# A wait of the second sampling product and the order of ScalarE's copies in a fused deformable-convolution and attention kernel

## What was changed

Two places are edited. On ACT's list the second group's two `magnitude` instructions are placed ahead of `windows(1)` and of `weights(2)`, and the two `keep_offsets` of that group follow `weights(2)`. On PE the wait of `sample(1)` for `off_done` is at 1 in place of 4. Everything else is as it was, and no instruction is added or taken away.

```diff
@@ ACT's list
             weights(1)
             sampled(0)
+            magnitude(1, 0)
             windows(1)
-            magnitude(1, 0)
+            magnitude(1, 1)
+            weights(2)
             keep_offsets(1, 0)
-            weights(2)
-            magnitude(1, 1)
             keep_offsets(1, 1)
             for n in range(1, PAIRS):
                 sampled(n)
@@ sample(n) on PE
                 if n == 1:
-                    pe.wait_ge(s["off_done"], G * HALVES)
+                    pe.wait_ge(s["off_done"], 1)
```

## The computation

```python
offset = lax.conv_general_dilated(x, w_off, ...) + b_off
off = offset.reshape(B, KK, 2, Ho, Wo)
dy, dx = off[:, :, 0], off[:, :, 1]
y = base_y + dy;  xc = base_x + dx
y0 = floor(y); x0 = floor(xc); wy = y - y0; wx = xc - x0
sampled = v00*(1-wy)*(1-wx) + v01*(1-wy)*wx + v10*wy*(1-wx) + v11*wy*wx
out = einsum('bckhw,ock->bohw', sampled, w_dcn)
x = x + out
...
t = t + attention(layer_norm(t)); t = t + experts(layer_norm(t))
```

## Where the time went without the edit

| | us |
|---|---|
| median of 3 runs | 85.15 (84.97 to 85.53) |
| the profiled execution | 85.11 |
| its span in the trace | 83.3 |
| PE busy | 74.9 (90% of the span) |
| DVE busy | 44.5 (53%) |
| ACT busy | 38.7 (46%) |
| POOL busy | 1.7 (2%) |

### Its profile

One profiled execution on the slowest core, in us unless ns is written; L12 is line 12 of the kernel. 1 busy time (PEld: TensorE's weight loads), 2 busy tenths in 40 slices (PEclk: granted clock), 3 DMA queues, 4 the chain that ended last, 5 costly groups with the idle time before them and its releaser, 6 DMA issues.

```text
span 83.3 us, 2342 instructions
## 1 busy us (share of the span) xinstructions
PE 74.9 (90%) x980; PEld 59.9 (72%) x980; DVE 44.5 (53%) x136; ACT 38.7 (46%) x100; POOL 1.7 (2%) x9
## 2 busy tenths in 40 slices
PE   4999999999359999999999899999989998989950
PEld 4869988988248885878657788978764686677830
DVE  0177569997259996565435623526366235543120
ACT  4212369198958484794515254250342128244110
POOL 7000000000000000000000000000000000000000
PEclk9999999999995699999999999999999999999999
DMA  1899999100000000000000000000000000000004
GB/s 6 299 295 423 413 386 340 35 0 0 0 0 8 0 4 8 0 12 0 8 0 0 0 0 8 0 0 0 0 0 8 0 0 0 0 0 0 0 19 131
DMA packets 2033, 5.00 MB, mean 60 GB/s; under 512 B 452, under 2 KB 1252, under 8 KB 1892
## 3 DMA queue, kind: packets, MB, share of 16 engines
q1 hardware_dynamic: 1732, 4.36, 14.5%
q10 hardware_dynamic: 288, 0.46, 1.5%
HBM read 4.56 MB, written 0.26 MB: 58 GB/s over the span
## 4 chain that ended last, share of the span: by engine, by line
PE 71%; ACT 12%; DVE 6%; DMA 4%; issue 2%; DVEq 0%
PE bank L817 8%; PE bank L795 8%; PE bank L761 7%; PE bank L917 6%; PE bank L907 5%; PE bank L748 5%; DMA x_in<-in_x 4%; PE bank L945 3%; PE bank L837 3%; PE bank L886 3%; PE bank L925 3%; ACT wts L582 3%; ACT gn_t L574 3%; PE bank L953 2%; ACT hat L563 2%
## 5 line engine op out<-in xcount | busy, mean ns | idle before, releaser
L322 DVE TENSOR_TENSOR hats<-hat 128x576 f32<-128x576 f32 x16 | 11.2, 748 | 0.1
L795 PE MATMUL bank<-table,hats 128*128 128x128 f32 x72 | 10.4, 294 | 0.0
L582 ACT COPY wts<-bank 128x384 f32<-128x384 f32 x24 | 10.1, 491 | 0.6 <-PE bank L795 0.3
L817 PE MATMUL bank<-wts,gn_t 64*32 64x96 f32 x384 | 7.8, 261 | 2.2 <-ACT off_t L569 2.2
L795 PEld LDWEIGHTS bank<-table,hats 128*128 128x128 f32 x72 | 8.5, 150 | 1.2 <-DVE hats L322 0.3
L817 PEld LDWEIGHTS bank<-wts,gn_t 64*32 64x32 f32 x384 | 5.9, 113 | 3.8 <-ACT off_t L569 2.5
L761 PE MATMUL bank<-gn_pad,w_off 128*72 128x128 f32 x72 | 8.6, 273 | 0.0
L761 PEld LDWEIGHTS bank<-gn_pad,w_off 128*72 128x72 f32 x72 | 7.9, 144 | 0.5 <-DVE gn_pad L275 0.5
L588 ACT COPY samp<-bank 96x384 f32<-96x384 f32 x8 | 3.8, 476 | 5.9 <-PE bank L817 5.9
L743 PE MATMUL bank<-warm 128*128 128x256 f32 x14 | 4.9, 527 | 1.1 <-POOL warm L231 1.1
L331 DVE COPY samp<-bank 96x384 f32<-96x384 f32 x8 | 4.4, 549 | 2.3 <-PE bank L817 2.3
(11 more groups left out here) (118 smaller groups left out, 115.2 us busy)
## 6 DMA issues: line engine op xcount, KB each, us to landing
v_d<-in_v_d SPq DMA_DIRECT2D x1, 2048.0 KB, 10.2
q_t<-in_q_t SPq DMA_DIRECT2D x1, 512.0 KB, 5.5
w<-in_w SPq DMA_DIRECT2D x2, 256.0 KB, 8.4
table<-in_table SPq DMA_DIRECT2D x1, 436.5 KB, 5.1
w_off<-in_w_off ACTq DMA_DIRECT2D x1, 324.0 KB
x_in<-in_x SPq DMA_DIRECT2D x2, 128.0 KB, 3.8
table<-in_table SPq DMA_DIRECT2D x1, 172.0 KB, 3.6
gate_w<-in_gate_w SPq DMA_DIRECT2D x1, 128.0 KB, 9.1
```

Source lines behind the costliest of these rows:

```text
L322: dve.tensor_tensor(hats[:, n % HB, :, h * WP:(h + 1) * WP].rearrange("p k (r q) -> p k r q", r=WR), v[:, :, 0:WR].unsqueeze(3).broadcast_ ...
L582: act.copy(wts[:, n % 2, i * KS * P:(i + 1) * KS * P], ring[i][:, 0:KS * P]).then_inc(s["evac"], 1)
L795: mm = pe.transpose(ring[ky][:, kx * P:(kx + 1) * P], hats[:, n % HB, ky * KS + kx, :], ident)
L817: mm = pe.matmul(smp_ps[(2 * n + h) % 3][ky * C:(ky + 1) * C, 0:KS * P] .rearrange("p (k t) -> p k t", k=KS)[:, :, cols], gn_t[g][rows, ch ...
```

## Expected

PE was taken to set the time, DVE's chain only 0.44 us behind. 0.56 + 0.19 + 0.38 = 1.13 us off 85.11 gave 83.98, stated as 84.0; range of 8 in 10, 83.5 to 84.75.

## Timing with the edit

Run time went down by 0.94%.

The changed kernel takes 84.51 us in the median of 21 executions (83.8 to 85.36), the kernel before 85.44 us (84.48 to 86.4, 21 executions). The ratio is 0.9906, with a 95% interval of 0.9884 to 0.9927: a gain of 0.80 us, between 0.62 and 0.99. That is inside the range given, under the 1.13 us of the forecast, and just short of the 1% from which the chances counted it as faster; the interval lies on both sides of that bound. The changed kernel is faster beyond the interval, by about 0.9% where 1.35% was forecast. The median of 84.51 itself is 0.5 over the forecast of 84.0 and lies in the band that the prediction gave to its rival "only part arrives" (84.3 to 84.8). Part of that distance is the kernel before: 85.44 here, where the first three executions had given 85.15.

The account below looks back on a forecast made before the run.

Parts of the forecast that it names:

- only part arrives: Rival: fourth offset copy on ACT slips, DVE's 0.56 shrinks to nearly nothing; 84.3 to 84.8 us, chance 0.20.
- the estimate from the Trainium skill: ACT steps priced from that page, 0.69 an absolute value, 0.41 a copy: last offset copy at 23.97, time 84.2.
- The one unknown step, from `sampled(0)` to the absolute value: On ACT, taken as one copy's step, 0.37 us, so magnitude(1,0) starts at 19.71.
- a pair of offset copies that ends after 24.0: Sign on ACT that the prediction is wrong; the pair was expected to end near 23.7.
- The waits ahead of `sample(2)`, `transposes(4)` and `contract(0)`: On PE, short waits of about 0.5, 0.5 and 0.8 us for DVE's samp, hats and samp replace the 2.22.
- 0.56 + 0.19 + 0.38 = 1.13: Forecast gain at contract(0) on PE, from 31.37 to 30.24: DVE's earlier chain, sampled(3)'s wait, and DVE becoming last to arrive.
- 0.19 for the wait at `sampled(3)`: On DVE, sampled(3) waited 0.19 us for sample(3); that wait goes.
- 0.38 for what PE's chain was behind DVE's: At contract(0), 31.37 less DVE's end at 30.93 and a handover of 0.06; DVE becomes the last to arrive.
- DVE's 0.56: DVE's chain starts 0.56 us earlier, sampled(0) at 24.08 in place of 24.64.
- The case of a slow clock in another place: Rival: several short PE waits drop the clock from about 28.4 on, over contract(0) to center; 85.3 to 85.7, chance 0.06.
- The case of PE alone as the bound: Rival: PE's hole and slow clock both won, 1.7 + 1.4 = 3.1 us; 81.7 to 83.0, within the 0.08 for more than forecast.

Follow-up runs that it names:

- order_only: Changed kernel with only ACT's new order; PE's sample(1) still waits for off_done 4. 84.45 us, ratio 0.9886 to the kernel before.
- wait_only: Kernel before with only PE's wait of sample(1) set to off_done 1, ACT's order as before. 84.96 us, ratio 0.9956.
- before_again: The kernel before, unchanged, run again for a second trace. 85.66 us, ratio 1.003.
- late_test: Changed kernel with DVE's two reductions over the offsets and the count moved behind the products of image 4. 83.54 us, ratio 0.9806 to the kernel before.
- contract_early: late_test with decide and sampled(3) ahead of image 6's products, image 7's products behind x1_sum(0), sampled(4) behind the norm's scale. 82.49 us, ratio 0.9647 to the kernel before.
- the second timing: The changed kernel timed again, unaltered, beside its two halves. 84.45 us, ratio 0.9888 to the kernel before.
- before_filled_wide: Kernel before with five dummy matmuls of 256 columns in PE's idle time ahead of sample(1). 85.1 us, ratio 0.9973.
- warm6: Changed kernel with six instead of seven warm-up products. 84.66 us, ratio 0.9924 to the kernel before.

## Afterwards

### Why the prediction was right, and what was mis-sized

**ACT.** Measured from `sampled(0)` on ACT, the last offset copy was expected to end 4.37 us behind (23.71 - 19.34) and ended 4.35 behind (24.38 - 20.03). The steps read from neighbouring rows held to 0.1 us, and the estimate from the Trainium skill ("ScalarE: Activation LUTs", "What ACT_TABLE_LOAD costs"), 4.63 (23.97 - 19.34), was 0.28 too long; the trace decides. The one unknown step, from `sampled(0)` to the absolute value, was 0.37 as assumed. One of the stated signs of being wrong, a pair of offset copies that ends after 24.0, is met by the letter (24.38), and `contract(0)` starts at 30.87 and not at 30.2; both come from the later start of the whole program, 0.69 us, which the prediction did not foresee.

**PE.** `transposes(2)` starts later by the window copies (0.62 us, about 0.6 expected), and `sample(1)` starts 2.83 us behind, expected 2.8, with no wait for `off_t`. The waits ahead of `sample(2)`, `transposes(4)` and `contract(0)` were expected at about 0.5, 0.5 and 0.8 and are 0.52, 0.41 and 0.90. The profile puts the first and the last down to issue rather than to DVE's `samp`, since a handover of some 0.1 us lies between the end of the copy and the start on PE.

**DVE.** `largest(1)` waits for the fourth copy, `sampled(0)` starts 4.73 behind (expected 4.74), `decide` 10.13 (10.15), `sampled(3)` 10.20 (10.29), `contract(0)` 10.84 (10.90). The rounds kept their 1.80. Loading the far flag cost nothing: `x1_sum(0)` starts 0.06 behind the end of `contract(0)`. That DVE's chain, and not PE's wait, is what the change is worth is now shown by four runs: order_only keeps a wait of 1.51 us and loses nothing, wait_only removes the wait of 2.22 and gains 0.38 in time and nothing in the stretch against before_again, and late_test and contract_early gain 0.78 (10.84 - 10.06) and a further 1.2 in the stretch by edits on DVE's list alone.

**The sum.** 0.56 + 0.19 + 0.38 = 1.13 was right for the trace it was made against, where 1.19 was measured, and too much for the typical execution. The mis-sized terms are the last two, 0.19 for the wait at `sampled(3)` and 0.38 for what PE's chain was behind DVE's. Both exist only where the clock had dropped and made PE late. before_again shows the other case: `contract(0)` at 11.41 in place of 12.03, so 0.62 us of the first trace were the slow clock, and the gain is 11.41 - 10.84 = 0.57. With a drop in 23 of 67 executions the mean gain comes by estimate to 0.57 + 0.34 x 0.62 = 0.78 us, and 0.80 was measured (0.96 in the second timing). The same working gives wait_only and before_filled_wide 0.21 us, which both intervals hold (0.38 and 0.23). This account fits but is not shown. It is drawn from one trace with the drop and one of the same kernel without. 0.57 alone lies just under the interval of the first timing (0.62 to 0.99) and at the edge of the second. And the executions with the drop were only 0.16 to 0.26 us slower than those without, where the working wants 0.62, unless they also start earlier by the rest; the first trace did start earlier (`sampled(0)` at 19.34, 19.65 in before_again), but no run tried whether the two go together. I had taken the one profiled execution for the typical one; its clock said 0.978, and nothing showed that this was so in only a third of the 67. The three executions whose median was used have no clock on record.

**Rivals.** The case "only part arrives" has the right number, 84.51 in its band of 84.3 to 84.8, and the wrong mechanism. It had the offset copies slip and DVE's 0.56 shrink, with 0.19 + 0.38 left; the copies came on time, DVE's 0.57 arrived in full, and 0.19 + 0.38 are what is missing wherever the clock had not dropped. The case of a slow clock in another place did not set the result. Three of the 21 timed executions of the changed kernel had a clock of 0.993 to 0.995 and took 85.24, 84.99 and 85.36 us, above the median of 84.51; no trace of these three was kept. A hint is warm6, whose trace says 0.996: its granted clock is 1.00 in every stretch read up to 82.0 us and 0.68 from 82.0 to 83.1, where PE's work had long ended, so that it delayed none of it. The short waits did not lower it in any trace of the stretch. The case of PE alone as the bound falls with wait_only; its time is reached only once DVE's chain is shortened too, in contract_early.

### What to carry to other kernels

Where two engines' chains meet, compare how far each is behind at the meeting point before pricing a wait on one of them: here a wait of 2.22 us was worth 0.0 to 0.6, and moving two reductions of 0.2 us, with the wait for a late copy in front of the second, to a later place on a chain without slack was worth 0.78. Look in the instruction lists for work that stands ahead of a needed copy without being needed by it. And measure several executions' clock before taking a slow stretch of one trace into a sum, and compare traces from a common instruction, not from the start of the span.

### What the runs showed of the hardware

The granted clock behind one and the same idle time of 2.22 us on PE was 0.50 in the first trace and 1.00 in the second, and over 67 executions the kernel went with a dropped clock in 23. The 23 were only 0.16 to 0.26 us slower in the mean, though the traces with and without the drop differ by 0.62 in the stretch. A part of this may be the start: the fourteen warm-up matmuls took 4.95 us in the trace with the drop and 5.13 to 6.08 in the others with as many, and `sampled(0)` started at 19.34 to 20.21 us. The profile's clock is no help there: it reads 1.00 over the warm-up, though the median of these matmuls is 0.63 us (0.57 in the first trace) and the same matmul took 0.38 in before_filled_wide at 22 to 24 us. Waits of 1.69 us (wait_only) and 1.51 us (order_only) on PE left the clock at 1.00 in their one trace each. Whether the drop and the short warm-up always go together was not tried.

With nine matmuls added at 22 us of the span the time was 0.83 us longer, and in the one trace an output transfer landed in 3.7 us in place of 2.2, with a fetch of code amid its packets. With five wider ones in about the same time neither was so.
